# Blank copies in one row, and coarser steps of score, value and projection work, in an attention and expert block

## What was changed

Three things are moved and none is added or left out. On SyncE the eight copies of blank rows are issued in one row behind the loads of the constants, before the loop over the batches. On POOL each group's four score products are issued together, and the value product behind them. On ACT and TensorE the copies and projections of the next batch come in other portions: the first chunk is projected and copied before the second half of the batch is transposed, and the other projections stand between whole groups of sums.

```diff
--- before.py
+++ after.py
@@ -146,7 +146,6 @@
         x_dram = io["x"].rearrange("n (p c) e -> n p c e", c=C)
 
         o_dram = scr["o"].rearrange("n h (p x) -> n p h x", p=P)
-        slot_parts, blank_parts = (a[0:SPARE].rearrange("(n r) e -> n r e", n=NB) for a in (scr["slots"], io["blank"]))
         block = ctx.enter_context(nc.Block())
 
         def steps(engine, batch):
@@ -185,6 +184,9 @@
                 sp.dma_start(kept[name][:, :], io[name].partition_broadcast(P)).then_inc(kept_in, 16)
             sp.dma_start(kept["ws2"][:, :, :], io["ws2"].rearrange("(c p) d -> p c d", p=P)).then_inc(kept_in, 16)
             sp.dma_start(flat(kept["b1T"][:, :, :]), io["b1T"]).then_inc(kept_in, 16)
+            for i in range(8):
+                part = slice(i * SPARE // 8, (i + 1) * SPARE // 8)
+                sp.dma_start(scr["slots"][part], io["blank"][part]).then_inc(blanked, 16)
 
             def batch(t, b, more=True):
                 if more:
@@ -193,15 +195,10 @@
                     sp.dma_start(x[b][:, :, :], x_dram[t + 2]).then_inc(x_in[b], 16)
                 sp.wait_ge(norm_v, 2 * t + 2)
                 sp.dma_start(o_dram[t], out[b][:, :, :, :].rearrange("p h c d -> p h (c d)")).then_inc(stored[b], 16)
-                if more:
-
-                    sp.dma_start(slot_parts[t], blank_parts[t]).then_inc(blanked, 16)
 
             with sp.Fori(0, NB // 2 - 1) as i:
                 for b in range(2):
                     batch(2 * i + b, b)
-            for part in range(NB - 2, NB):
-                sp.dma_start(slot_parts[part], blank_parts[part]).then_inc(blanked, 16)
             for b in range(2):
                 sp.wait_ge(stored[b], 16)
             for n in range(2):
@@ -254,14 +251,11 @@
 
             def batch(t, b, more=True):
 
-                score_products(t, b, 1, range(CU - 1))
+                score_products(t, b, 1)
                 value_products(t, b, 0)
-                score_products(t, b, 1, range(CU - 1, CU))
                 if more:
-                    score_products(t + 1, 1 - b, 0, range(2))
+                    score_products(t + 1, 1 - b, 0)
                 value_products(t, b, 1)
-                if more:
-                    score_products(t + 1, 1 - b, 0, range(2, CU))
 
             pool.wait_ge(ident_in, 16)
             score_products(0, 0, 0)
@@ -325,8 +319,9 @@
                 probabilities(t, 0)
                 if more:
                     modulate(t + 1, 1 - b, range(1))
-                    copy_qkv(t + 1, 1 - b, range(3))
+                    copy_qkv(t + 1, 1 - b, range(1))
                     modulate(t + 1, 1 - b, range(1, 2))
+                    copy_qkv(t + 1, 1 - b, range(1, 3))
                 probabilities(t, 1)
                 if far:
                     deviation(t + 2)
@@ -592,21 +587,17 @@
             def batch(t, b, more=True):
                 if more:
                     turn(t + 1, 1 - b, range(1))
-                sum_scores(t, b, 1, range(3))
+                    project(t + 1, range(1))
+                    turn(t + 1, 1 - b, range(1, 2))
+                sum_scores(t, b, 1, range(CU))
                 if more:
-                    project(t + 1, range(2))
-                sum_scores(t, b, 1, range(3, CU))
-                if more:
-                    turn(t + 1, 1 - b, range(1, 2))
-                    project(t + 1, range(2, 3))
+                    project(t + 1, range(1, 3))
                 sum_values(t, 0)
                 if more:
                     project(t + 1, range(3, CU + 1))
                     sum_scores(t + 1, 1 - b, 0, range(2))
-                    project(t + 1, range(CU + 1, C - 1))
-                    sum_scores(t + 1, 1 - b, 0, range(2, 3))
-                    project(t + 1, range(C - 1, C))
-                    sum_scores(t + 1, 1 - b, 0, range(3, CU))
+                    project(t + 1, range(CU + 1, C))
+                    sum_scores(t + 1, 1 - b, 0, range(2, CU))
                 sum_values(t, 1)
 
             pe.wait_ge(mod_v, 6)
```

## The program it belongs to

```python
mod = (_silu(c) @ wmod).reshape(8, 6, 1, -1)          # sa, ca, ga, sb, cb, gb
h = _layernorm(x) * (1 + ca) + sa                     # x is 8 x 1024 x 128
Q, K, V = proj(Wq, bq), proj(Wk, bk), proj(Wv, bv)    # n s (h d): 16 heads of 8
scores = einsum('nqhd,nkhd->nhqk', Q, K) * scale
attn = softmax(scores, -1)
x = x + ga * (einsum(...attn, V).reshape(n, s, e) @ Wo.T + bo)
h = _layernorm(x) * (1 + cb) + sb
x = x + gb * moe(h)                                   # 8 experts, top 2, and a shared one
```

## Where the time went without the edit

| | before |
|---|---|
| time, median of 3 runs | 871.91 us (871.79 to 876.91) |
| the profiled execution: its own time | 871.91 us |
| its span in the profile | 870.1 us |
| PE (TensorE matmul) busy | 769.0 us (88%) |
| PEld (weight load) busy | 669.0 us (77%) |
| POOL busy | 629.7 us (72%) |
| DVE busy | 625.6 us (72%) |
| ACT busy | 364.9 us (42%) |

### Profiler output for the unedited kernel

How to read it: one execution, slowest core, us unless ns; L and a number is a source line. 1 busy time by engine, 2 the same in 40 slices (tenths; PEclk the granted TensorE clock), 3 DMA queues, 4 the chain that set the end, 5 groups by cost and what they waited for, 6 DMA issues and landing times.

```text
span 870.1 us, 15499 instructions
## 1 busy us (share of the span) xinstructions
PE 769.0 (88%) x4923; PEld 669.0 (77%) x4923; DVE 625.6 (72%) x1187; ACT 364.9 (42%) x754; POOL 629.7 (72%) x422
## 2 busy tenths in 40 slices
PE   4799999999999989379887879999999999998774
PEld 3587888878888878376774737779999999998761
DVE  5379999999999978866688372225665666668862
ACT  4314243232414110268485252445565565565320
POOL 0998999999999995630672777774677755558870
PEclk9899999999999999689999998999999999999896
DMA  5311414324141841154242111133555555456774
GB/s 170 84 31 22 130 30 123 76 77 126 25 127 24 229 128 25 24 193 147 73 141 53 53 47 52 48 89 90 156 154 161 166 162 156 145 154 224 234 270 163
DMA packets 63466, 99.66 MB, mean 115 GB/s; under 512 B 26160, under 2 KB 36672, under 8 KB 63008
## 3 DMA queue, kind: packets, MB, share of 16 engines
q1 hardware_dynamic: 51584, 70.95, 27.3%
q0 software_dynamic: 10944, 26.23, 11.0%
q10 hardware_dynamic: 864, 1.57, 0.5%
HBM read 64.11 MB, written 35.67 MB: 115 GB/s over the span
## 4 chain that ended last, share of the span: by engine, by line
PE 40%; POOL 6%; ACT 4%; DVE 4%; issue 3%; DMA 1%; ACTq 0%; POOLq 0%; SPq 0%; DVEq 0%
PE ps L1002 12%; PE ps L970 6%; PE ps L961 5%; PE ps L991 3%; PE ps L993 3%; PE ps L992 3%; POOL results_scratch L880 3%; ACT feed_space L1082 2%; PE ps L979 1%; PE ps L950 1%; PE ps L1010 1%; PE ps L931 1%; PE ps L923 1%; DMA feed_space<-results_scratch 1%; POOL feed_space L889 1%
## 5 line engine op out<-in xcount | busy, mean ns | idle before, releaser
L230 POOL TENSOR_TENSOR attend_qk_prod<-attend_qkv 128x2048 f32<-128x2048 f32 x64 | 240.3, 3849 | 20.1 <-ACT attend_qkv L314 19.5
L579 PE MATMUL ps<-attend_qk_prod,ident 128*128 128x256 f32 x896 | 203.5, 384 | 15.5 <-DMA attend_qk_prod<-attend_qk_prod 9.2
L579 PEld LDWEIGHTS ps<-attend_qk_prod,ident 128*128 128x128 f32 x896 | 170.6, 192 | 45.0 <-DMA attend_qk_prod<-attend_qk_prod 6.8
L880 POOL DMA_INDIRECT results_scratch<-feed_space,feed_ex x142 | 143.0, 1007 | 78.4 <-DVE feed_space L1394 46.9
L866 POOL DMA_INDIRECT slots_scratch<-feed_h_rows,feed_slot x128 | 126.5, 988 | 92.0 <-DVE feed_slot L1299 53.7
L1112 ACT ACTIVATE feed_space<-ps,b 128x256 f32<-128x256 f32 x284 | 111.6, 475 | 122.6 <-PE ps L993 122.4
L432 DVE TENSOR_TENSOR attend_pv_prod_dve<-ps,attend_qkv 128x2048 f32<-128x2048 f32 x48 | 108.0, 2276 | 0.0
L439 DVE TENSOR_REDUCE attend_sums<-attend_pv_prod_dve 128x128 f32<-128x2048 f32 x48 | 107.8, 2273 | 0.0
L991 PE MATMUL ps<-feed_x_split,w_high 128*128 128x256 f32 x284 | 87.8, 309 | 8.3 <-issue 6.7
L1002 PE MATMUL ps<-feed_w,feed_space 128*128 128x128 f32 x688 | 85.0, 277 | 4.1 <-issue 3.0
L314 ACT ACTIVATE attend_qkv<-ps 128x384 f32<-128x384 f32 x64 | 30.5, 487 | 134.4 <-PE ps L562 134.4
(11 more groups left out here) (228 smaller groups left out, 1343.5 us busy)
## 6 DMA issues: line engine op xcount, KB each, us to landing
feed_w<-in_w_parts SPq DMA_DIRECT2D x43, 256.0 KB
slots_scratch<-in_blank SPq DMA_DIRECT2D x8, 1153.8 KB, 8.7
feed_ex<-slots_scratch SPq DMA_DIRECT2D x71, 130.0 KB
attend_qk_prod<-attend_qk_prod POOLq DMA_DIRECT2D x16, 512.0 KB, 4.5
mod_rows<-in_w_parts SPq DMA_DIRECT2D x28, 256.0 KB
attend_x<-in_x SPq DMA_DIRECT2D x8, 512.0 KB, 7.2
o_scratch<-attend_out SPq DMA_DIRECT2D x8, 512.0 KB, 4.2
merged<-in_x SPq DMA_DIRECT2D x8, 512.0 KB, 3.8
```

The source lines that it names most:

```text
L230: nc.gpsimd.tensor_tensor(qk_prod[c % QK_RING][:, :, :, :], q.unsqueeze(3).to_broadcast([P, D, H, H]), kk.unsqueeze(2).to_broadcast([P, D, ...
L579: last = nc.tensor.matmul(score[g][:, j, :], ident[:, :], flat(qk_prod[c % QK_RING][:, d, :, :]), start=d == 0, stop=d == terms - 1)
L880: nc.gpsimd.indirect_dma_start(scr["results"], bass.IndirectOffsetOnAxis(ap=to(ex[m % RX])[:, q, :], axis=0), y[b][:, q, :], None).then_in ...
```

## Forecast, written ahead of the run

It took PE, DVE and POOL as full in the attention half, so no order could win more than about 1%. To 871.9 us it added 15 for the copies and 3.5 for the order: 890 us, range 877 to 904.

## Timing with the edit

The edit cost 1.4% of the run time.

The changed kernel takes 886.05 us (median of 4 runs, 884.49 to 887.79) against 873.84 us for the kernel before on the same chip (4 runs, 871.79 to 876.91): a ratio of 1.0141, with a 95% interval of 1.0109 to 1.0174, or about 12 us. The executions of one kernel differ by up to 5 us, so small differences are read from the traces and not from single times. The profiled execution took 883.99 us, its span is 882.1 us, and its busy times hardly differ from those of before (PE 767.3 us, DVE 628.7, POOL 629.1). What changed is where the engines stand still.

What follows compares the result with a forecast made beforehand.

Steps and rivals of the forecast that it cites:

- The term for the copies: Start of the attention half: eight blank copies in one row on SyncE's queue cost about 15 us, once.
- the term for the order: Attention batches: TensorE's hole and POOL's wait cost 0.5 us a batch after overlap, 3 to 4 us over seven batches.
- All engines are full, so an order can only open holes: Attention half: PE, DVE and POOL busy 48.6 to 49.5 of 50 us; no order can win more than about 1%.
- The copies take 52 us and hold up the load of x for batch 2 to 83 us; 15 us lost: SyncE's queue: eight copies at 6.5 us delay the x load to near 83 us; DVE needs it at 67.56.
- the prediction's other side: SyncE's queue: x load not held, engines taking both in turn; new order only moves POOL's value products into slack; 872 us.
- the same wait: DVE's wait of about 15 us for batch 2's x load; the folding transfers' delay was said to fall inside it.
- Nothing comes back for taking the copies out of the batches: Attention batches: spreading the copies over them had cost nothing visible, so moving them gains nothing.
- The order costs 0.5 us per batch, 3 to 4 us: Attention batches: TensorE's hole of about 2 us, partly paid by 0.8; POOL waits about 1 us for the second chunk's copy.
- The sum: Whole kernel: 871.9 + 15 for the copies + 3.5 for the order = 890.4, rounded to 890 us.

## Looking back

### Why the prediction was right in time and wrong in its main step

The prediction was 890 us (877 to 904), slower by over 1% with a chance of 0.85; measured were 886.05 us, a ratio of 1.0141 (1.0109 to 1.0174). The direction and the range held. The step that carried most of the sum did not: that the load of x for batch 2, behind the copies on the same queue, makes DVE wait 15 us. That the time came out near is luck in part. The term for the copies was too large (15 us; moved alone they cost 8.7) and the term for the order too small (3.5 us; the order alone costs 8.1), and the two misses nearly cancel.

**The main cause.** The eight copies of blank rows, issued in one row at 22.9 to 29.6 us, made the first folding transfer (the DMA, issued by POOL, that adds one half of a score product onto the other, and for which TensorE's first sums wait) land 20.2 us after its issue instead of 9.0, and TensorE's first score sums began at 44.08 instead of 32.87 us. With the copies moved alone, in the old order, DVE's first row maximum (the first step of the softmax) comes 11.8 us later and the kernel takes 881.68 us, 8.7 more than before. With the folding of batch 0 taken out and the copies left in their row, the changed kernel falls from 886.05 to 869.56 us, 16.5 less; with the copies spread over the batches the same edit gives 8.5 (881.13 to 872.63 us), so 8.0 us are what the row costs through the folding transfers of batch 0. The second cause, as large when taken alone, is the new order: it takes 881.13 us against 873.01. Put on top of the row it adds 4.4 us.

**All engines are full, so an order can only open holes.** In the steady batches, 1 to 6, this held within the 1% that the prediction allowed: the quickest variant of the new order took 39.60 us per batch, against 39.84 before. But the start and the last batches were not full, which windows from 150 to 250 us cannot show. The kernel before waits 6.3 us for its first folding transfer, and taking the folding out of batch 0 brought kernels with the slower order back to the time of before or under it (872.63 and 869.56 us, against 873.01).

**The copies take 52 us and hold up the load of x for batch 2 to 83 us; 15 us lost.** This step failed, in both halves. The size: 6.5 us per copy was estimated from times to landing, which were 7.3 us at least and 8.7 in the median for the copies spread over the batches. In a row, the first landed at about 33.7 us and the last by 59.6, some 4 us each. The mechanism: the load was held behind the copies (32.1 us to landing, against 6.8 with the copies spread), so the prediction's other side, that it would not be held, did not come true either. But it landed at 62.7 us, before the 67.56 at which even the kernel before reads it, and the kernel without folding in batch 0, with the same load behind the same copies (29.3 us to landing), was the fastest of all at 869.56 us. What stood on the path was the folding transfer, which the prediction named and set aside, saying that its delay falls inside the same wait. It falls earlier, at TensorE, with nothing yet in the pipeline to hide it. The first row maximum of the changed kernel is 12.7 us late; that this is near the 15 predicted is chance.

**Nothing comes back for taking the copies out of the batches.** Wrong by about 3 us of time: without folding in batch 0 the row is 3.1 us faster than the spread copies. Between batch 6 and 7 the kernel before needs 43.10 us, the changed one 39.53: the last two copies, issued together ahead of the loads for the expert half, had put a folding transfer to 9.2 us (9.4 and 9.7 in the two other kernels with spread copies, 4.5 in those with the row) and opened a hole of 5.9 us on DVE, against 1.0 to 1.2 with the row. It could be read in the trace of before, in the stretch from 290 to 330 us.

**The order costs 0.5 us per batch, 3 to 4 us.** The waits were right and the size too small. TensorE's wait for the modulated rows (1.25 to 1.5 us) and POOL's for the copy of the second chunk (1.0 to 1.15 us) are both there, and a steady batch takes 0.66 us more. That is 3.3 us over five batches, near the 3 to 4 predicted. But the order alone measures 8.1 us. The term left out is the distance from batch 0 to 1, where TensorE waits 3.99 us and not 2, worth 3.9 us. Both waits are links of one loop over a batch and not two costs to be added: TensorE's wait, its four score sums, the copy of the second chunk, POOL's products, DVE's work up to the next row maximum, 40.5 us in all. Putting one score sum into TensorE's hole took POOL's wait away as well and gave 39.60 us per batch, 879.44 us; projecting the second chunk earlier left TensorE's hole at 1.10 us and still gave 40.10.

**The sum.** The row alone costs 8.7 us and the order alone 8.1, which makes 16.8, while both together cost 12 to 13. With the new order in place the row costs 4.9 us, since of the 11.2 us by which its first row maximum is later 1.2 are absorbed in batch 0 and 4.2 come back behind batch 6 (by the row maxima of the two profiled executions). In the old order the late start is not absorbed but grows by 2.2 us from batch 0 to 1, which is most of why the two do not add up.

**Why the folding transfer suffers so much** is not shown by a run of its own; this part is argued from counts. Between 32 and 55 us the 16 DMA engines of the changed kernel moved 436 packets, 205 of them of 8 KB or more, and these carry nearly all of the 8.03 MB. A copy of 1,153.8 KB in two packets for each of 16 engines gives 36 KB a packet, which fits. At some 4 us per copy, one packet takes about 2 us, an estimate. The folding transfer has 144 packets, nine per engine; if each waits for one large packet, that is 18 us, near the 20.2 measured. The Trainium skill, "DMA: Bandwidth & Descriptors", section "Queues, rings and completion order", says that an engine takes its queues in turn and changes over only at a packet's end. The 20.2 us agree with it, and so do the 9.0 us of the kernel before, where every packet from 23 to 34 us was under 8 KB.

### What to carry to other kernels

A bulk transfer that nobody waits for is not free when a small one on another queue is waited for: ask which waited-for transfers are in flight beside it, above all at the start, where the pipeline is empty. Put it where none is, or let the first steps do without the small one; here that was worth 16.5 us, of which 8.5 would have come without the row too. And where all engines look full, look for the loop that closes over one period: adding up its links gives the distance, and one piece of work moved can free more than one wait in it. Here one score sum done earlier took away TensorE's wait and POOL's, and 5 to 7 us of time.

### What the runs showed of the hardware

- A folding transfer of 512 KB, issued by POOL, lands in 4.5 us with little beside it, in 8.6 to 9.7 beside other traffic and in 18.7 to 20.2 when issued beside the start of the row of copies on SyncE's queue.
- After 17.3 us without sums TensorE's granted clock was 0.50, the lower of its two levels (1.2 of 2.4 GHz), from 44 to 50 us, and then 1.00. After a wait of 6.3 us in the kernel before it was 0.76 on average from 32.8 to 39. Windows of the changed kernel (us from:to, length, busy us and instructions of PE, PEld, DVE, ACT and POOL, granted clock, DMA share, GB/s):

```profile
44.00:50.00 6.00, 5.92 (x14) 4.76 (x15) 0.00 (x0) 0.00 (x0) 1.99 (x1) 0.50 0.98 326
50.00:59.00 9.00, 9.00 (x43) 7.93 (x43) 0.00 (x0) 0.00 (x0) 8.92 (x5) 1.00 0.92 256
```

  The same 56 records of sums took 15.24 us instead of 13.76, so this adds 1.5 us to the 11.2 of the late transfer.
- DVE's `offset` operation, on 8 elements per partition, takes 0.28 to 1.44 us in the steady batches of the kernels measured here. In three of them it ends within 0.1 us of the end of a POOL instruction (DVE at 231.62 and POOL at 231.60 before, 249.70 and 249.67 in the changed kernel, 246.42 and 246.40 with the second chunk projected earlier). The Trainium skill, "SBUF — State Buffer", section "SBUF: two separate sides", says that a DVE operation with two SBUF inputs and a GpSimd operation that reads SBUF share one pair of ports, and that whichever starts first holds it for its whole instruction. The steady batches agree. At the start of the kernel before the trace shows more: the operation runs from 27.55 to 35.87 us, past the points at about 28.3 and 31.9 where POOL goes from one product to the next, and ends with the last of them at 35.84: there it waited for more than one instruction. So a tiny operation becomes a link between two engines' schedules.
